# Vision tower with attention and routed experts: token rows asked for three blocks ahead, and another order at the hand-over from attention

### What does this kernel compute?

```python
h = tok(x)                                  # wavelet split, gates, merge; h is [8, 256, 256]
h = h + attn(layernorm(h))                  # 16 heads of 16; out @ Wo.T + bo
h = h + ffn(layernorm(h))

def ffn(x):                                 # E = 8 experts, DIM = 256, HIDDEN = 1024
    logits = x @ router_w + router_b
    top1 = argmax(softmax(logits))
    for i in range(E):
        a, g = split(x @ w1[i] + b1[i], 2)
        y = (a * sigmoid(g)) @ w2[i] + b2[i]
        out = out + where(top1 == i, y, 0)
    return out
```

### What does the change do?

Gathers run three blocks ahead, not two, and no longer wait for a scatter. The order of the tiles is turned round: the second window (in SBUF) comes first, the first window (from DRAM) second. The second window is scaled by `rec` in eight pieces on VectorE, not in one on GpSimd. `wo` is the first load of the stage; the attention rows are loaded after two of the four groups of `h`. The bias loads, which go into the buffer of the attention rows, wait for all 16 transposes, not for 8.

```diff
+AHEAD = XSLOTS - 1
...
 def rows_of(dram, g):
-    return dram.rearrange("(b w p) c -> w p b c", w=NWIN, p=P)[g // 2, :, 4 * (g % 2):4 * (g % 2) + 4, :]
+    return dram.rearrange("(b w p) c -> w p b c", w=NWIN, p=P)[NWIN - 1 - g // 2, :, 4 * (g % 2):4 * (g % 2) + 4, :]
...
 # sync
-sp.dma_start(attn[:, :, :], o_dram.rearrange("(b p) c -> p b c", p=P)).then_inc(attn_in, 16)
 sp.dma_start(wo[:, :, :], wo_t.rearrange("(k p) n -> p k n", p=P)).then_inc(wo_in, 16)
...
 for g in range(1, NG):
+    if g == NG // 2:
+        sp.dma_start(attn[:, :, :], o_dram.rearrange("(b p) c -> p b c", p=P)).then_inc(attn_in, 16)
     sp.dma_start(xh[:, LN_GROUP * g:LN_GROUP * (g + 1), D:2 * D], rows_of(h_dram, g)).then_inc(h_in[g], 16)
...
-sp.wait_ge(attn_turned, TT // 2)
+sp.wait_ge(attn_turned, TT)
 # gpsimd
-pool.tensor_tensor(o_pv (p (b h) d), o_pv, rec broadcast, ALU.mult).then_inc(scaled2, 1)
...
-pool.wait_ge(scaled2, 1)
...
-for k in range(2):
+for k in range(AHEAD):
     load_block(k)
 pool.wait_ge(blocks_ready, 1)
 for k in range(BLOCKS):
...
     if k:
         send_block(k - 1)
-    if k + 2 < BLOCKS:
-        if k >= 2:
-            pool.wait_ge(y_sent[k % 2], 16 * (k // 2))
-        load_block(k + 2)
+    if k + AHEAD < BLOCKS:
+        load_block(k + AHEAD)
 # tensor, project(i)
-w, b = i // B, i % B
+w, b = NWIN - 1 - i // B, i % B
...
 if w == 0 and b == 0:
     pe.wait_ge(attn_in, 16)
+if w == 1:
+    pe.wait_ge(scaled2, b + 1)
+if i == 0:
     pe.wait_ge(wo_in, 16)
-if w == 1 and b == 0:
-    pe.wait_ge(scaled2, 1)
 # vector, ahead of its other work in the stage
+for b in range(B):
+    dve.tensor_tensor(o_pv[:, b, :, :], o_pv[:, b, :, :], rec[:, b, :].unsqueeze(2).broadcast_to([P, HEADS, HD]),
+                      ALU.mult).then_inc(scaled2, 1)
```

More of the change, by code:

```diff
@@ L1192, in _ @@
         def _(pool):
[L1193 to L1196, removed]
             pool.memset(ones[:, :], 1.0).then_inc(made, 1)
@@ L1628, in place @@
                     ins = dve.tensor_scalar(where[1][:, i, :], within, place_f[:, 1, i:i + 1],
-                                            float(P * (2 * (i % B) + i // B + 1)), ALU.is_equal, ALU.mult)
+                                            float(P * (2 * (i % B) + NWIN - 1 - i // B + 1)), ALU.is_equal, ALU.mult)
                     if i + 1 < t.stop:
```

### Where does the old version spend its time?

The page is one execution under the profiler, slowest core; times in us unless marked ns, Lnnn a source line. Parts: engine busy times, 40 slices in busy tenths (PEclk is TensorE's granted clock), DMA queues, the critical chain, the costliest instruction groups (busy, mean ns, idle before and its releaser), DMA issues. The chain is left out here.

```text
span 859.2 us, 15257 instructions
## 1 busy us (share of the span) xinstructions
PE 640.5 (75%) x5888; PEld 524.2 (61%) x5888; DVE 563.6 (66%) x931; ACT 394.0 (46%) x611; POOL 300.4 (35%) x267
## 2 busy tenths in 40 slices
PE   0018859878887996888795675587779779798995
PEld 0014349766666895666674464476668767687884
DVE  7888647777773176888802467685567557587883
ACT  0053305444443361455521236274556556476772
POOL 5401521012324205111133500263536355465663
PEclk9999985598989956999998776698899889899998
DMA  9212752023332103222124931013353332310000
GB/s 243 54 49 104 207 185 73 2 74 92 95 94 81 51 2 111 75 63 71 37 57 122 361 133 66 25 55 138 123 174 114 126 120 70 135 59 29 8 7 0
DMA packets 40454, 79.21 MB, mean 92 GB/s; under 512 B 7755, under 2 KB 27677, under 8 KB 37680
## 3 DMA queue, kind: packets, MB, share of 16 engines
q1 hardware_dynamic: 33024, 61.46, 22.5%
q0 software_dynamic: 5728, 13.65, 5.2%
q10 hardware_dynamic: 1632, 3.15, 1.4%
HBM read 64.23 MB, written 16.74 MB: 94 GB/s over the span
## 5 line engine op out<-in xcount | busy, mean ns | idle before, releaser
L1377 PE MATMUL psum<-w1p,xt 128*128 128x512 f32 x552 | 146.1, 401 | 2.8 <-DVE xt L1706 2.8
L1377 PEld LDWEIGHTS psum<-w1p,xt 128*128 128x128 f32 x552 | 106.5, 193 | 26.2 <-DVE xt L1706 3.6
L1693 DVE TENSOR_TENSOR w1p<-w1s,w1p 128x2048 fp32r<-128x2048 f32 x46 | 106.9, 2327 | 18.7 <-ACT w1p L1478 18.7
L924 DVE TENSOR_REDUCE negm<-ps_attn 128x2 bf16<-128x512 f32 x128 | 83.3, 686 | 39.5 <-PE ps_attn L696 39.1
L641 POOL COPY q<-mrow 8x1024 bf16<-8x1024 bf16 x32 | 33.3, 1040 | 172.4 <-ACT mrow L847 172.4
L1478 ACT ACTIVATE w1p<-w1s 128x2048 fp32r (+1 forms) x46 | 88.2, 1919 | 3.4 <-issue 1.0
L932 DVE TENSOR_TENSOR st<-ps_attn,st 128x512 f32<-128x512 f32 x128 | 81.7, 683 | 5.9 <-PE ps_attn L718 5.7
L1377 PE MATMUL psum<-w2p,ut 128*128 128x256 f32 x552 | 81.9, 302 | 0.8 <-DVE ut L1711 0.8
L694 PE MATMUL ps_attn<-k,q 96*128 96x256 bf16 x256 | 71.0, 305 | 13.6 <-DMA k<-k_scratch 12.5
L853 ACT ACTIVATE st<-st 128x1024 f32<-128x1024 f32 x64 | 67.7, 1060 | 27.3 <-DVE st L932 27.3
L1377 PEld LDWEIGHTS psum<-w2p,ut 128*128 128x128 f32 x552 | 75.8, 208 | 0.9 <-DVE ut L1711 0.9
(11 more groups left out here) (219 smaller groups left out, 1151.1 us busy)
## 6 DMA issues: line engine op xcount, KB each, us to landing
w1s<-in_w SPq DMA_DIRECT2D x8, 2048.0 KB, 9.3
k<-k_scratch SPq DMA_DIRECT2D x192, 64.0 KB, 2.3
w2s<-in_w SPq DMA_DIRECT2D x8, 1024.0 KB, 5.6
rpv<-in_ext_v POOLq DMA_DIRECT2D x32, 128.0 KB, 2.8
rows_scratch<-xh SPq DMA_DIRECT2D x4, 1024.0 KB, 4.4
q_scratch<-parts SPq DMA_DIRECT2D x8, 384.0 KB, 2.9
k_scratch<-parts SPq DMA_DIRECT2D x8, 384.0 KB, 3.8
q<-q_scratch ACTq DMA_DIRECT2D x6, 512.0 KB, 10.6
```

What stands on the lines that cost most here:

```text
L924: dve.tensor_reduce(negm[:, n % 2, 2 * pair:2 * pair + 2], ps[:, pair, :].rearrange("p (b k) -> p b k", b=2), AX.X, ALU.max, negate=True). ...
L1377: ins = pe.matmul(out, x[a][c], w[b][c], start=False, stop=(stop and i == 2 and c == n - 1))
L1693: dve.tensor_tensor(w1p[1][:, half, :, :, :], w1s[:, bass.ds(e % WSLOTS, 1), :, :].rearrange("p o c (a h n) -> p (o c) a h n", a=2, h=HALV ...
```

### What were the times without the change?

| | |
|---|---|
| median of 3 runs | 861.19 us (857.79 to 865.34) |
| profiled execution: its own time, its span | 861.2 us, 859.2 us |
| mean granted TensorE clock | 0.878 |
| busy share: PE, DVE, ACT, POOL | 75%, 66%, 46%, 35% |
| chain that ended last, largest shares | issue 24%, POOL 9%, PE 5%, DVE 3% |
| feed-forward stage, where its first load is issued | 463.64 us |
| first gather issued; last scatter issued | 542.56 us; 852.55 us |

### Did it help?

The edit saved 6.4% of the run time.

The change takes the median from 860.72 us (857.79 to 865.34) to 806.23 us (802.22 to 808.37): a ratio of 0.9357, 95% interval 0.930 to 0.9414. The profiled execution after took 802.22 us, the fastest of its four runs, with a span of 800.0 us and a mean granted clock of 0.899. So the traces differ by 59.2 us, a little more than the medians, 54.5 us.

A forecast was written before the change was run, and what follows sets the result against it. The prediction took TensorE in the expert stage to be held up by the gather of the next block's token rows. Sum: 861 - 36 - 3 + 2 = 824 us, perhaps 2 us less for eight later blocks: 822 us, range 810 to 840.

The forecast's parts named there:

- the wait that the change takes away: Expert stage: transposes wait about 5.2 us for the gather in every second or third block; issuing 11 us earlier removes it.
- the largest term: Twelve expert-stage blocks between 568.95 and 740.31 us: 36 us saved by gathers three blocks ahead, from a ceiling of 39 us.
- the lowered clock behind each wait: Expert stage: after a wait the same two transposes take 0.69 us instead of 0.38 us; this slowness should go too.
- the pace that the blocks would reach: Expert stage: 11.03 us per block, as late blocks without weight loads, instead of 14.28 us in twelve earlier blocks.
- a ceiling of 39 us on twelve blocks: Expert stage: most that twelve blocks can save, 12 x (14.28 - 11.03) = 39 us, of which 36 was taken.
- weight loads and weight slots: Expert stage: loads share the DMA engines and two slots refill at the faster pace, so 36 us, not 39.
- eight later blocks: Later expert-stage blocks that also show short waits: may give 2 us more.
- The hand-over: From attention to the output weights: weights issued first land some 3 us sooner, scaling moves to VectorE; net gain about 3 us.
- The charge: Stores of normalised rows held until sixteen attention tiles are turned, then bunched, ending before the first gather: 2 us added.
- The way to a slower kernel: Expert stage: gathers still end behind weight transfers, bunched stores delay the first gather by 10 us: 868 us; chance 0.02.

### Why was the prediction wrong?

The forecast was 822 us with a range of 810 to 840; measured were 806.2 us. The direction was right, and so was the wait that the change takes away; the largest term was too small, because the forecast took its pace without waits from blocks that still waited.

**What bounded the blocks.** The forecast said that the gather of token rows holds up TensorE in the expert stage, that asking one block earlier takes this wait away, and that the lowered clock behind each wait comes back too. All of it was measured. This is the main cause of the outcome: with the gathers three blocks ahead and nothing else changed, the kernel took 810.6 us against 856.8 us, and TensorE was busy without a gap from block 2 to block 22. It works because the request for the next gather hung behind the previous gather's landing, by way of the transposes, ScalarE's copy, both parts of `w2` and a scatter: a loop of at least 11.0 us per block, longer where the gather was large or shared the DMA engines with a weight load, against 10.54 us of work on TensorE. With a third block of lead a gather is issued 13.05 us before its rows are used. The gathers beside weight loads still took 7.0 to 9.0 us to land, about as long as before (7.6 to 8.3 us), but all of that now passes while TensorE has work.

**The step that failed: the pace that the blocks would reach.** The forecast took 11.03 us per block as the pace without waits, from late blocks in which no weights are loaded, and so put a ceiling of 39 us on twelve blocks. These late blocks, whose short waits it mentioned but priced at 2 us, were not free. Their transposes each waited 0.25 us for a gather, so they went at the pace of the same loop; and that loop was at its shortest there, since those blocks hold no rows and their gathers land in 3.1 us, not in the 4.4 us of full ones away from weight loads. A run of the kernel before with most of the weight traffic left out shows it: from block 14 to block 22 it took 92.0 us, nearly as with that traffic (92.8 us), and not the 84.3 us of the kernel after. The pace without waits, measured after the change, is 10.54 us. Over the 20 blocks from block 2 to 22 that is 20 x (11.03 - 10.54) = 9.8 us of the miss. Another 3 us were taken off the ceiling for weight loads and weight slots, which cost TensorE no wait at the faster pace, and eight later blocks were priced at 2 us where 92.8 - 8 x 11.03 = 4.6 us was to be had even by the forecast's own pace. Together that is the difference between the 38 us of the forecast and the 53.4 us measured.

**The hand-over.** The forecast gave it 3 us for the earlier start and charged 2 us for the row stores that go out in a bunch. The start was right: TensorE began 3.7 us sooner after the stage's first load, the first add 2.9 us sooner. The charge was not needed. The four stores were issued from 514.68 us on, and the DMA engines were quiet from about 527 us, ahead of the first gather at 533.32 us. In the trace the way to the first block became 4.6 us shorter; the kernel with the new hand-over alone took 855.7 us against 856.8 us, at a ratio of 0.996 (0.992 to 0.9999): 1 to 3 us, hardly clear of noise.

**The way to a slower kernel.** The forecast named gathers that end behind the weight loads however early they are asked. The first half of that is real: in the kernel before, the gathers beside loads of `w1` landed within 0.6 us of the end of the load. With the scatter merely moved behind the gather, the gather was issued 3 us earlier; one that was issued 2 us before its load still landed only 0.9 us before the load was in, six waits of 3.4 to 4.8 us stayed, and the kernel took 848.3 us in one run. But 13.05 us from issue to use is more than the 9.0 us of the slowest gather, and so no wait was left.

What stays open: the block stage accounts for 53 us in the trace, while the longer lead alone gave 46 us by its medians (ratio 0.9468, 0.9415 to 0.9521). The stages ahead of the change varied by up to 9 us between executions, so a few us can't be placed. And 4 us of the miss may not be the forecast's: it started from 861 us, while 17 runs of the kernel before, taken beside those of the single changes, have a median of 856.8 us.

### What carries over to other kernels?

"Two ahead" in the source says little: follow the request for the next transfer back through the waits to the landing of an earlier one, and count how many blocks that loop spans; if it is one, every delay of the transfer is a delay of the block. Before a stretch of the trace is taken as the pace without waits, look whether the engine still waits there for the same thing, be it for 0.25 us, and whether the blocks there have the same data in them. Here that pace was TensorE's own busy time per block at a granted clock of 1.00, 10.54 us.

### What was not expected of the hardware?

A gather of up to 128 rows of 2 KB landed in 4.4 us (median of nine) with little other traffic, and in 7.7 us beside a 2 MB load that was issued 1.2 us earlier and took 8.8 us. How long GpSimd was busy with it went into that time: for the gather of block 4 it was 1.0 us in the kernel before, 2.0 us with the weight loads cut down and 2.9 us with the gather ahead of the scatter, and the rows landed in 3.3, 4.3 and 5.2 us. Why GpSimd's part differs is not shown.

The transfers in the trace of before, queue by queue (packets, MB, share of the DMA engines' time), from 665 to 667.5 us and from 667.5 to 670 us:

```profile
q1 hardware_dynamic: 119, 0.97, 92.5%
q0 software_dynamic: 47, 0.10, 9.8%
...
q1 hardware_dynamic: 60, 0.36, 34.4%
q0 software_dynamic: 81, 0.26, 25.8%
```

Queue q0 carries the gather and the scatter, q1 the weights. While the load ran in full, the gather's queue got about a tenth of the time, and most of its bytes moved when the load was running out. With the gather ahead of the scatter it got more, 21.1% against 79.9% from 666 to 669 us, and the gather still landed only 0.9 us before the load. The Trainium skill, "DMA: Bandwidth & Descriptors", section "Queues, rings and completion order", says that each DMA engine goes round-robin between the queues that have work, a packet at a time. The trace agrees that the two interleave, but the shares of time were far from equal. The packets were not alike either: as the profile counts them, those of q1 were of 8 KB on average (0.97 MB in 119), those of q0 of 2 KB (0.10 MB in 47).

A gather whose rows are all out of bounds, as in the last four blocks, was not free: it still landed only after 3.1 us, and took GpSimd 2.0 us.
